# A Mamba and feed-forward kernel with the x projection, the step projection and the one-hot spread laid out over all 128 rows and columns of the array

### Which function is being tuned?

```python
xn = _layernorm(x)
# Mamba branch, on layernorm(xn) * g + b
xi, z = jnp.split(xh @ W_in, 2, axis=-1)            # 512 inner channels each
xc = silu(causal_conv4(xi) + conv_b)
x_dbl = xc @ W_xp                                    # the x projection: 512 -> 16 + 16 + 16
dt_lo, Bm, Cm = jnp.split(x_dbl, [16, 32], axis=-1)
delta = softplus(dt_lo @ W_dt + dt_bias)             # the step projection: 16 -> 512
def step(h, inp):                                    # 16 states for each of the 512 channels
    h = h * exp(dt_t[..., None] * A) + (dt_t * u_t)[..., None] * B_t[:, None, :]
    return h, einsum('bdn,bn->bd', h, C_t)
y = (ys + xc * D_skip) * silu(z)
attn = y @ W_out + xn
# feed-forward branch, 768 hidden, integer weights times 1/127
ffn = (silu(xn @ wg.T) * (xn @ wu.T)) @ wd.T
out = x + attn + ffn
```

### What was edited?

Three kinds of product use the whole 128 x 128 array:

- the x projection's weights had 64 columns; they are laid out twice, so that they have 128, and its result `xp_rows` has 128 rows, of which the second 64 repeat the first;
- the step projection took 16 rows of the weights and of `xp_rows`; it takes 128, of which 112 rows of weights are zero;
- the one-hot spread took 64 rows; it takes 128.

GpSimd clears `W_t` at the start, and the load of the step weights waits for that; it is one DMA instead of two. ACT's copy into `xp_rows` has 128 partitions instead of 64. The number of matmuls and the columns that each streams stay as they are. Besides, the stage `XI` of DVE is written as three stages `TAP` for each tile at the same places in the plan, and the places of the drives, which a rule gave (`LEAD`, `POOL_PAIRS`), are written out in tables (`STEP_KINDS`, `DRIVE_SPOTS`), where no step is marked as of the new kind `s`. The program is built with a smaller scratch area for DMA.

```diff
-        W_x = sb("W_x", [P, CT, GROUPS * GROUP])
-        W_t = sb("W_t", [GROUP + R, CT // GROUPS, P])
+        W_x = sb("W_x", [P, CT, P])
+        W_t = sb("W_t", [P, CT, P])
...
-        xp_rows = sb("xp_rows", [GROUPS * GROUP, L])
+        xp_rows = sb("xp_rows", [P, L])
...
-            for n in range(GROUPS):
-                sp.dma_start(W_t[GROUP * n:GROUP * n + R, :, :],
-                             w_dt.rearrange("r (c g d) -> r c g d", g=GROUPS, d=P)[:, :, n, :]).then_inc(xp_weights_in, 16)
+            sp.wait_ge(step_weights_cleared, 1)
+            sp.dma_start(W_t[0:R, :, :], w_dt.rearrange("r (c d) -> r c d", d=P)).then_inc(xp_weights_in, 16)
...
-                        pe.wait_ge(xp_weights_in, 16 * (1 + GROUPS))
+                        pe.wait_ge(xp_weights_in, 32)
...
-                        last = pe.matmul(bank[0:GROUPS * GROUP, :], W_x[:, c, :], late_u if c == CT - 1 else XC[:, c, :],
+                        last = pe.matmul(bank[:, :], W_x[:, c, :], late_u if c == CT - 1 else XC[:, c, :],
                                          start=(c == 0), stop=(c == CT - 1))
...
-                    n = GROUP * (i % GROUPS)
-                    product(name, i, row, lambda c: W_t[n:n + R, i // GROUPS, :], lambda c: xp_rows[n:n + R, :], 1)
+                    product(name, i, row, lambda c: W_t[:, i, :], lambda c: xp_rows[:, :], 1)
...
-                        last = pe.matmul((y_du if i == 1 else decay_p)[:, j, :], eye[0:GROUPS * GROUP, r:r + 1].to_broadcast([GROUPS * GROUP, P]),
+                        last = pe.matmul((y_du if i == 1 else decay_p)[:, j, :], eye[:, r:r + 1].to_broadcast([P, P]),
                                          xp_rows[:, :], start=True, stop=True)
...
-                    nc.scalar.activation(xp_rows[:, :], bank[0:GROUPS * GROUP, :], ACT.Copy).then_inc(done, 1)
+                    nc.scalar.activation(xp_rows[:, :], bank[:, :], ACT.Copy).then_inc(done, 1)
...
+            nc.gpsimd.memset(W_t[:, :, :], 0.0).then_inc(step_weights_cleared, 1)
             nc.gpsimd.memset(power[:, :, :], -0.5).then_inc(power_made, 1)
...
-        "w_xp": np.ascontiguousarray(np.concatenate([m for half in np.split(pairs, GROUPS, axis=1) for m in (low, half)], axis=1)),
+        "w_xp": np.ascontiguousarray(np.concatenate([m for half in np.split(pairs, GROUPS, axis=1) for m in (low, half)] * (P // (GROUPS * GROUP)), axis=1)),
...
-    nc = Bacc("TRN2", target_bir_lowering=False, num_devices=CORES)
+    nc = Bacc("TRN2", target_bir_lowering=False, num_devices=CORES, dynamic_dma_scratch_size=2048)
```

More of the change, by code:

```diff
@@ L30 @@
 DECAY_RING = 4
-LEAD = 3
 SKIP_PAIR = 4
@@ L72 @@
     ("XSILU", 3): (None, -43.8, None, None), ("WARM", 1): (-81.9, None, None, None),
-    ("WARM", 2): (-79.7, None, None, None),
+    ("WARM", 2): (-79.7, None, None, None), ("TAP", 0): (None, None, -41.5, None),
+    ("TAP", 1): (None, None, -41.5, None), ("TAP", 2): (None, None, -41.5, None), ("TAP", 3): (None, None, -38, None),
+    ("TAP", 4): (None, None, -38, None), ("TAP", 5): (None, None, -38, None), ("TAP", 6): (None, None, -38, None),
+    ("TAP", 7): (None, None, -38, None), ("TAP", 8): (None, None, -38, None), ("TAP", 9): (None, None, -38, None),
+    ("TAP", 10): (None, None, -38, None), ("TAP", 11): (None, None, -38, None),
 }
@@ L106 @@
     ("DUP", 3): (None, 26.5, None, None), ("VAR", 0): (None, -22.8, None, None),
+    ("TAP", 0): (None, None, -16.4, None), ("TAP", 1): (None, None, -16.4, None),
+    ("TAP", 2): (None, None, -16.4, None), ("TAP", 3): (None, None, -16.4, None),
+    ("TAP", 4): (None, None, -16.4, None), ("TAP", 5): (None, None, -16.4, None),
+    ("TAP", 6): (None, None, -15.9, None), ("TAP", 7): (None, None, -15.9, None),
+    ("TAP", 8): (None, None, -15.9, None), ("TAP", 9): (None, None, -15.9, None),
+    ("TAP", 10): (None, None, -15.9, None), ("TAP", 11): (None, None, -15.9, None),
 }
@@ L138 @@
     ("DUP", 2): (None, 15, None, None), ("DUP", 3): (None, 23.6, None, None), ("VAR", 0): (None, -26, None, None),
+    ("TAP", 0): (None, None, -16.8, None), ("TAP", 1): (None, None, -16.8, None),
+    ("TAP", 2): (None, None, -16.8, None), ("TAP", 3): (None, None, -16.3, None),
+    ("TAP", 4): (None, None, -16.3, None), ("TAP", 5): (None, None, -16.3, None),
+    ("TAP", 6): (None, None, -15.5, None), ("TAP", 7): (None, None, -15.5, None),
+    ("TAP", 8): (None, None, -15.5, None), ("TAP", 9): (None, None, -15.2, None),
+    ("TAP", 10): (None, None, -15.2, None), ("TAP", 11): (None, None, -15.2, None),
 }
@@ L171 @@
     ("DUP", 2): (None, 15.8, None, None), ("DUP", 3): (None, 23.3, None, None), ("VAR", 0): (None, -26.4, None, None),
+    ("TAP", 0): (None, None, -16.4, None), ("TAP", 1): (None, None, -16.4, None),
+    ("TAP", 2): (None, None, -16.4, None), ("TAP", 3): (None, None, -16.4, None),
+    ("TAP", 4): (None, None, -16.4, None), ("TAP", 5): (None, None, -16.4, None),
+    ("TAP", 6): (None, None, -15.3, None), ("TAP", 7): (None, None, -15.3, None),
+    ("TAP", 8): (None, None, -15.3, None), ("TAP", 9): (None, None, -14.5, None),
+    ("TAP", 10): (None, None, -14.5, None), ("TAP", 11): (None, None, -14.5, None),
 }
@@ L217, in banks_of @@
     return fill_at, spare_fills
-POOL_PAIRS = [
[4 rows of a table removed]
+POOL, SBUF, PSUM = "psd"
+STEP_KINDS = [
+    ["ddddpddd", "ddpddddp", "pdpddpdd", "ddpdpdpd"],
+    ["pddpddpd", "dpddpddp", "dpddpddd", "ddpdpdpd"],
+    ["dpdddpdp", "dpddpdpd", "ppdpdddp", "pdddpdpd"],
+    ["dpddpddd", "pddpdpdd", "dddppdpd", "ddpdpddd"],
+]
+DRIVE_SPOTS = [
[4 rows of a table added]
 ]
@@ L239, in mamba_ffn_rows @@
     LAST = NB - 1
-    assert L == 512 and NB == len(POOL_PAIRS) and BC_SLOTS >= PAIRS
+    assert L == 512 and NB == len(STEP_KINDS) and BC_SLOTS >= PAIRS
     plans = (FIRST_PLAN, SECOND_PLAN, THIRD_PLAN, LAST_PLAN)
@@ L258, in mamba_ffn_rows @@
     pe_stages, act_stages, dve_stages, pool_stages = map(stages_of, ENGINES)
+    tap_order = [(i // (K - 1), i % (K - 1) + 1, row) for step in sorted(dve_stages) for name, i, row in dve_stages[step]
+                 if name == "TAP" and i % (K - 1) < K - 2]
     fill_at, spare_fills = banks_of(pe_stages, plans)
-    by_pool = [s % PAIRS in POOL_PAIRS[b][s // PAIRS] for b in range(NB) for s in range(STEPS)]
+    kinds = [kind for row in STEP_KINDS for tile in row for kind in tile]
+    by_pool = [kind == POOL for kind in kinds]
+    in_sbuf = [kind != PSUM for kind in kinds]
     pool_before = [sum(by_pool[:g]) for g in range(NB * STEPS + 1)]
     own_before = [g - pool_before[g] for g in range(NB * STEPS + 1)]
[L271 to L275, removed]
+    ring_steps = [g for g in range(NB * STEPS) if not in_sbuf[g]]
+    ring_before = [g - sum(in_sbuf[:g]) for g in range(NB * STEPS + 1)]
+    before_of, last_in = [], {True: -1, False: -1}
+    for place in in_sbuf:
+        before_of.append(last_in[place])
+        last_in[place] = len(before_of) - 1
+    drives_after, drives_before = {False: {}, True: {}}, {False: {}, True: {}}
+    spots = [STEPS * b + spot for b, row in enumerate(DRIVE_SPOTS) for tile in row for spot in tile]
+    for g, spot in enumerate(spots):
+        at, late = int(spot // 1), int(spot % 1 > 0)
+        (drives_before if late else drives_after)[by_pool[g]].setdefault(at + late, []).append(g)
     ctx = ExitStack()
@@ L360, in mamba_ffn_rows @@
         ints_in, late_weights_in = sem("ints_in"), sem("late_weights_in")
-        ints_made, a_made = sem("ints_made"), sem("a_made")
+        ints_made, a_made, step_weights_cleared = sem("ints_made"), sem("a_made"), sem("step_weights_cleared")
         power_made, norm_in_made, sum_parts_made = sem("power_made"), sem("norm_in_made"), sem("sum_parts_made")
@@ L855, in decays @@
                 use_set(EXP_SET)
-                if by_pool[g]:
+                if in_sbuf[g]:
                     place = decay_p[:, :, :]
@@ L862, in decays @@
                 else:
[L863 to L866, removed]
+                    n = ring_before[g]
+                    place = decay[:, n % DECAY_RING, :, :]
+                    if n >= DECAY_RING:
+                        act.wait_ge(scanned, ring_steps[n - DECAY_RING] + 1)
                 for j in range(2):
@@ L942, in stage @@
                                                 ALU.subtract, ALU.mult).then_inc(xn_made if name == "XN" else xh_made, 1)
[L943 to L953, removed]
+                elif name == "TAP":
+                    i, j = divmod(i, K - 1)
+                    j += 1
+                    if j == 1:
+                        dve.wait_ge(conv_scaled, CT * row + i + 1)
+                    else:
+                        dve.wait_ge(conv_step, tap_order.index((i, j - 1, row)) + 1)
+                    bank, done = wait_filled(dve, "XI", i, row)
+                    nc.vector.scalar_tensor_tensor(
+                        out=CPRE[:, i, j:L], in0=bank[:, 0:L - j], scalar=taps[:, i, K - 1 - j:K - j],
+                        in1=CPRE[:, i, j:L], op0=ALU.mult, op1=ALU.add,
```

(42 more changed lines are left out.)

### Where does the old version spend its time?

The page is one execution under the profiler, slowest core; times in us unless marked ns, Lnnn a source line. Parts: engine busy times, 40 slices in busy tenths (PEclk is TensorE's granted clock), DMA queues, the critical chain, the costliest instruction groups (busy, mean ns, idle before and its releaser), DMA issues.

```text
span 505.6 us, 6284 instructions; the slowest of 8 cores (499.9 to 505.6 us)
## 1 busy us (share of the span) xinstructions
PE 474.2 (94%) x2184; PEld 334.0 (66%) x2184; DVE 464.9 (92%) x368; ACT 363.4 (72%) x542; POOL 422.7 (84%) x196
## 2 busy tenths in 40 slices
PE   8999987999999996899999999999998996999996
PEld 6336765686558875495567877668456883666885
DVE  4867989999999999999999899999999999999993
ACT  3687998699988578599868678769889634676330
POOL 1007899589899999969789999999998999999981
PEclk9865887888888899988888888888897997888888
DMA  7669201001389300102268600100388401000001
GB/s 214 202 172 308 84 0 41 1 1 43 75 279 281 116 21 3 41 1 42 47 215 271 196 33 11 41 1 1 64 264 269 133 21 63 0 2 1 1 0 41
DMA packets 16863, 45.50 MB, mean 90 GB/s; under 512 B 1792, under 2 KB 11456, under 8 KB 12992
## 3 DMA queue, kind: packets, MB, share of 16 engines
q1 hardware_dynamic: 16544, 44.85, 29.2%
q10 hardware_dynamic: 288, 0.26, 0.1%
HBM read 39.86 MB, written 5.24 MB: 89 GB/s over the span
## 4 chain that ended last, share of the span: by engine, by line
PE 46%; DVE 18%; ACT 13%; POOL 10%; issue 10%; DMA 1%; POOLq 0%; DVEq 0%; SPq 0%; ACTq 0%
PE y_du L658 13%; PE general L518 12%; DVE h L1055 11%; PE general L525 9%; POOL h L1134 7%; ACT decay L869 4%; DVE CPRE L950 3%; PE general L545 3%; ACT L686 3%; PE general L569 3%; PE general L556 3%; DVE drive L1027 2%; POOL h L1147 2%; ACT decay_p L869 2%; PE decay_p L631 1%
## 5 line engine op out<-in xcount | busy, mean ns | idle before, releaser
L1134 POOL TENSOR_TENSOR h<-h,BC 128x1024 f32<-128x1024 f32 x128 | 299.3, 2359 | 49.2 <-ACT BC L793 31.9
L1055 DVE TENSOR_TENSOR_SCAN h<-decay,drive 128x1024 f32<-128x1024 f32 x83 | 188.8, 2275 | 3.3 <-PE y_du L658 1.9
L658 PEld LDWEIGHTS y_du<-eye,h 128*128 128x128 f32 x1024 | 134.0, 155 | 47.7 <-issue 23.2
L658 PE MATMUL y_du<-eye,h 128*128 128x128 f32 x1024 | 150.8, 303 | 12.7 <-POOL h L1134 8.0
L869 ACT ACTIVATE decay<-DELTA,negA 128x511 f32<-128x511 f32 x170 | 111.7, 710 | 1.4 <-DVE h L1055 1.2
L1027 DVE TENSOR_TENSOR drive<-y_du,BC 128x1024 f32<-128x1024 f32 x83 | 102.1, 1230 | 9.0 <-DMA BC<-rows_out 1.7
L1055 DVE TENSOR_TENSOR_SCAN h<-decay_p,h 128x1024 f32<-128x1024 f32 x43 | 98.0, 2279 | 1.7 <-ACT decay_p L869 1.3
L869 ACT ACTIVATE decay_p<-DELTA,negA 128x511 f32<-128x511 f32 x86 | 55.6, 679 | 21.9 <-DVE h L1055 21.8
L1147 POOL TENSOR_TENSOR h<-YGT,BC 128x1024 f32<-128x1024 f32 x23 | 54.4, 2364 | 12.7 <-PE y_du L658 12.7
L686 ACT ACT_TABLE_LOAD x46 | 59.0, 1283 | 2.5 <-PEq L1216 1.7
L518 PE MATMUL general<-XNT,W_u 128*128 128x512 f32 x96 | 52.9, 691 | 0.4 <-DVE HG L966 0.4
(11 more groups left out here) (100 smaller groups left out, 430.0 us busy)
## 6 DMA issues: line engine op xcount, KB each, us to landing
BC<-rows_out SPq DMA_DIRECT2D x30, 1024.0 KB, 7.3
XHT<-out SPq DMA_DIRECT2D x4, 512.0 KB, 4.2
out<-XHT SPq DMA_DIRECT2D x8, 256.0 KB, 2.2
CPRE<-x SPq DMA_DIRECT2D x3, 512.0 KB, 9.5
out<-CPRE SPq DMA_DIRECT2D x3, 512.0 KB, 3.1
W_in<-w_in SPq DMA_DIRECT2D x2, 512.0 KB, 8.4
rows_out<-xp_rows SPq DMA_DIRECT2D x8, 128.0 KB, 3.4
HG<-w_gate SPq DMA_DIRECT2D x1, 768.0 KB, 7.5
```

The source lines that it names most:

```text
L658: last = pe.matmul(yT[:, t * P:(t + 1) * P], h[:, (STEPS * b + s) % H_RING, j, t * P:(t + 1) * P], eye[:, :], is_transpose=True, start=(pa ...
L1055: nc.vector.tensor_tensor_scan(h[:, g % H_RING, :, :].rearrange("p a b -> p (a b)"), decayed.rearrange("p a b -> p (a b)"), driven.rearran ...
L1134: nc.gpsimd.tensor_tensor(hs, hs, BC[:, n, 2:2 + hs.shape[1], :], ALU.mult).then_inc(weighted, 1)
```

### What were the times without the change?

| what | before |
|---|---|
| time, median of 3 runs | 507.07 us (506.39 to 508.17) |
| span of the profiled execution, slowest core | 505.6 us |
| spans of the 8 cores | 499.9 to 505.6 us |
| mean granted TensorE clock of the slowest core | 0.828 |
| mean granted clock of the 8 cores | 0.828 to 0.909 |
| PE busy | 474.2 us (94%) |
| DVE busy | 464.9 us (92%) |
| POOL busy | 422.7 us (84%) |
| ACT busy | 363.4 us (72%) |

### What happened to the run time?

The edit saved 0.91% of the run time.

| what | before | after |
|---|---|---|
| time, median | 506.79 us (4 runs) | 502.45 us (501.31 to 503.11, 4 runs) |
| ratio, 95% interval | | 0.9909 (0.9890 to 0.9928) |
| span of the profiled execution, slowest core | 505.6 us | 500.9 us |
| spans of the 8 cores | 499.9 to 505.6 us | 494.6 to 500.9 us |
| mean granted clock, slowest core / all | 0.828 / 0.828 to 0.909 | 0.963 / 0.838 to 0.976 |

A forecast was written before the change was run, and what follows sets the result against it. DVE was taken to set the pace over the whole span, with PE close behind. 507.07 less 1.6 us of scan waits gave 505.5 us, and a little for later stages 505.3 us, range 502.6 to 507.3 us.

The forecast's parts named there:

- The clock in the opening: Opening, 34 to 36 us: with all array rows in use, PE's clock holds about 0.81 instead of falling to 0.50.
- The catch-up of PE: Opening, by 47 us: at 0.81 PE catches up some 6 us of work, little of which reaches the end.
- The spread's own gain swallowed: DVE's 1.00 us wait for the spread's copy goes, but the drive at 47.15 us, waiting for a DMA, swallows it.
- What was left in the opening: After 50 us: the 1.6 us that two scans wait for PE's sums is saved.
- Nothing gets shorter by itself: Whole span: no matmul or column added, so only PE's clock can move; later stages give little (505.5 to 505.3 us).

### Why was the prediction too small?

The change took 0.9% off, from 506.79 to 502.45 us (ratio 0.9909, 0.9890 to 0.9928). The forecast was 505.3 us with a range of 502.6 to 507.3 us: the right direction, about four tenths of the size, and the measured time just below the range.

The main cause, as the runs show it: with all three products wide, PE lost less time, by two ways of about the same worth, and DVE, which sets the pace, waited less for it. One way is the granted clock in the opening, which no longer stays at 0.50; the other is that PE no longer changes between products of different size in the later sequences. With the products wide in the first sequence alone the ratio was 0.9952 (0.9935 to 0.9969), 2.4 us; the step to the full change, 2.2 us, comes from the three later sequences. With all of them narrow and the rest of the change kept it was 0.9994 (0.9974 to 1.0015).

**The clock in the opening: right.** The prediction read from a busy PE at a granted clock of 0.50 (1.2 GHz) that narrow work was behind it, and expected 0.81 to hold. It held: 0.50 for 10 to 17 us on every core before, not at all on six cores after. The spread's 64 rows matter most. With only the spread put back, all eight cores had 10 to 14 us at 0.50; with only the spread wide, two had none and six 3.4 us. That PE never stopped is true of the slowest core of before, busy in all of 24 to 30 us when its clock fell, and not of three others (cores 0, 1 and 5), where the fall came behind an idle stretch. The width decided how long it lasted: core 1 fell from 1.00 to 0.50 behind 2.59 us of idle PE before and behind 2.21 us after, for 10.2 us with the 64-row spread and for 3.4 us with the 128-row one. The Trainium skill, "TensorE: Matmul & The Clock Gate", Part 1, ties the gate to how busy PE has been and warns of idle gaps. The falls behind 2.59 and 2.21 us of idle PE agree with it; by that alone a PE busy in all of 34 to 36 us would have kept its clock, or got it back. The measurement decides: the clock stood at 0.50 there with 64-row products, and at 0.81 with 128-row ones, although PE then idled a little (1.71 of 2.00 us busy).

The catch-up of PE was put at some 6 us, from 18 us times 0.31 over 0.81, which is 6.9 us. From 27 to 50 us PE then started 78 matmuls instead of 60 and was free for 3.4 us. The forecast time did not use this number.

**The spread's own gain swallowed: right in the outcome, only in part for the reason given.** Four spread matmuls fell from 3.76 to 2.36 us (forecast 2.3). From here on a distance is that between the starts of two DVE instructions, as a mean of eight cores. The one over DVE's wait for the spread's copy fell from 2.44 to 1.18 us, and 1.16 us of this was taken back: 0.40 us at the drive behind it that waits for a DMA (3.26 to 3.66 us), as forecast, and 0.76 us at the first drive (1.57 to 2.33 us), which was not.

**What was left in the opening: right in kind, too low in size.** The term was 1.6 us, for two scans that waited for PE's sums on one core (at 55 and 68 us). These two lost no time to PE any more: 1.69 to 1.27 and 1.92 to 1.27 us, 1.1 us in the mean, as not every core had had the waits. A scan at 49 us went from 1.63 to 1.17 us as well. With the products wide in the first sequence alone the whole gain was 2.4 us.

**Nothing gets shorter by itself: wrong, and this is the step that failed.** The prediction held that without fewer matmuls or columns only the clock could move, and left 0.2 us for everything behind the opening. But at no change of the weight tile's size did PE load weights ahead. From a group of 128-row matmuls over one step projection to the second group behind it PE took 3.52 us with 16 rows and 3.16 us with 128, both at 0.81. There are 16 step projections, and the x projection's 64 columns cost too: from the `y_du` group ahead of its second half to the product behind it, 4.47 us narrow and 4.20 us wide. Most of this PE time is off DVE's path. Where PE ends last it counts: DVE's gating product at 277 us waited 1.4 us for PE with the later sequences narrow and 0.2 us with all wide. On the cores at 0.81 the later widths took 0.35 us off DVE's time from 129 to 158 us, 1.65 us from 248 to 280 us and 0.36 us from 369 to 371 us, 2.4 us in all, against the 2.2 us between the two ratios. Of the 1.65 us the step projection's width gives 1.02 us and the x projection's 0.63 us: with the step projection alone narrow the stretch took 31.04 us, between 31.67 and 30.02 us. The signs were in the trace of before: weight loads that began together with their matmul at each change of size. The Trainium skill, "TensorEngine Tiling (Array Packing)", Key Properties, states that changing the tiling mode drains TensorE; the trace agrees, with 0.36 us for the way into and out of one 16-row product.

**No term for what the padding costs: a small miss the other way.** The first two step projections used different rows of the array and ran side by side before (starts at 26.08 and 26.09 us); wide they run one after the other, 24.90 and 25.95 us. So the first comes out sooner and the spread, behind the second, starts later. Counted from the start of the last matmul of the x projection, at 0.81, the instruction ahead of the first drive began 0.43 us sooner (4.01 to 3.58 us) and the first drive 0.40 us later (5.67 to 6.07 us); the distance between them, 1.57 us before and 2.33 us after in the mean, was 1.56 us with the step projection narrow again. It cost less than the clock gave back in the same opening.

**What stays open.** The gain of the later sequences depends on the clock. From 248 to 280 us the cores at 0.96 or more took 29.70 us with narrow and with wide products, and 31.67 against 30.02 us at 0.81. On a chip whose clock was higher (a mean of 0.911 against 0.870 for the kernel before) a run with only the later sequences wide gained 1.0 us at a ratio of 0.9980 (0.9958 to 1.0003), and six of its eight profiled cores were at 0.96 or more there. This fits, but no run of that kernel on the first chip confirms the 2.2 us directly. The dip at about 380 us, which also went away, explains little of it: its stretch took 0.2 us less in the mean of eight cores. Why the clock fell with PE busy on some cores and only behind an idle stretch on others, no run here shows.

### What carries over to other kernels?

A matmul's time isn't its columns alone: look in the weight loads for those that begin together with their matmul although TensorE had waited for nothing, and price the way into and out of a product whose tile has another size than its neighbours. Where a busy TensorE shows 0.50, look at how much of the array the products use; padding with zeros or copies cost no TensorE time by itself here (2.27 us for four spread matmuls either way), except where two narrow products had run side by side. A gain on a busy second engine is worth only what the pacing engine's waits for it add up to, so collect those over the whole span and not only beside the visible dip.

### What did the runs show of the hardware?

- With products on 64 of 128 rows the granted clock stood at 0.50 while TensorE was busy in 2.00 of 2.00 us; with the same products on 128 rows it stayed at 0.81 in the opening on six of eight cores.
- Behind 2.2 to 2.6 us without work both kinds fell from 1.00 to 0.50 on core 1: for 3.4 us with 128-row products, for 10.2 us with 64-row ones.
- At the same clock (0.81) four 512-column float32 matmuls took 2.27 us on 128 rows and on 64, and 2.39 us on 64 rows right behind a 128-row product.
- A 16-row product between 128-row ones lengthened TensorE's sequence by 0.36 us; its weight load began with its matmul, instead of 0.13 us ahead.
- Two 16-row products on different rows of the array started 0.01 us apart and ran side by side.
